# First and second expert products in pairs, and the routing shares in one run per partition

## The diff under test

Five things change together. TensorE makes the first products of two experts, then the second products of the two experts before them, and the lag becomes two experts. VectorE's last routing step writes `cw` in another order, (pair, half of the experts, tile, expert) where it was (pair, tile, expert), in two instructions for a group of whole pairs and four where a single unit is left over. The load of a half of the shares is then one contiguous run of DRAM for every partition (14,336 bytes) where it was eight runs of 1,792 bytes. The rows of the second bias are loaded in the new order, by six transfers where it was one. ScalarE's copy `turn_in` and the place of `turn_out` follow the new order of the products.

```diff
-LAG = 3
+LAG = 2
...
+        b2_last = vx[0:32, 12672:12672 + 256]
...
-                rows = cw_rows[2 * m * UT * E:(2 * m * UT + t) * E, :]\
-                    .rearrange("(o t h r) c -> o h t (r c)", o=1, h=2, r=4)[:, half]
-                sp.dma_start(cw_b[half][:, 0:t * 4 * TP].rearrange("p (t c) -> p t c", t=t), rows.to_broadcast([128, t, 4 * TP]))\
-                  .then_inc(d_cw[half], 16)
+                r0 = 2 * m * UT * E + half * t * 4
+                row = cw_rows[r0:r0 + t * 4, :].rearrange("(o r) c -> o (r c)", o=1)
+                sp.dma_start(cw_b[half][:, 0:t * 4 * TP], row.to_broadcast([128, t * 4 * TP])).then_inc(d_cw[half], 16)
...
-            sp.dma_start(b2_blk, ffn_b2).then_inc(s["d_ffn2"], 16)
+            by_half = ffn_b2.rearrange("(n t h e) c -> n h t e c", n=2, h=2, e=4)
+            for n in range(2):
+                for half in range(2):
+                    r = n * 64 + half * 32
+                    sp.dma_start(b2_blk[r:r + 32, :], by_half[n, half]).then_inc(s["d_ffn2"], 16)
+            for half in range(2):
+                sp.dma_start(b2_last[half * 16:half * 16 + 16, :], by_half[0, half, 0:4, :, 0:256]).then_inc(s["d_ffn2"], 16)
...
-            for k in range(E * NM + LAG):
+            for k in range(0, E * NM + LAG, 2):
                 m, e = k // E, k % E
                 if m < NM:
                     up_product(m, e)
-                if k == 1:
+                    up_product(m, e + 1)
+                if k == 0:
                     turn_weights(1)
                 if k == LAG:
-                    pe.wait_ge(s["d_ffn2"], 32)
+                    pe.wait_ge(s["d_ffn2"], 112)
                     pe.wait_ge(s["g_logit"], 3)
                 if k >= LAG:
                     down_product((k - LAG) // E, (k - LAG) % E)
+                    down_product((k - LAG) // E, (k - LAG) % E + 1)
...
-                if m >= 1 and e == LAG + 1 and m < NM:
+                if 1 <= m < NM and e == LAG:
                     turn_out(m - 1)
...
-                    if m >= 1 and e == LAG - 1:
+                    if m >= 1 and e == 1:
                         turn_in(m - 1)
...
-                    dve.tensor_tensor(cw[:, t0 * E:t1 * E], pb, kp, ALU.mult).then_inc(s["g_cw"], 1)
+                    full = (t1 - t0) // (2 * UT) * 2 * UT * E
+                    for lo, hi, t in ((0, full, 2 * UT), (full, (t1 - t0) * E, UT)):
+                        for half in range(2):
+                            if lo < hi:
+                                src_of = "p (m t h e) -> p m h t e"
+                                a, b = (ap[:, lo:hi].rearrange(src_of, t=t, h=2, e=4)[:, :, half] for ap in (pb, kp))
+                                dst = cw[:, t0 * E + lo:t0 * E + hi].rearrange("p (m h t e) -> p m h t e", h=2, t=t, e=4)[:, :, half]
+                                ins = dve.tensor_tensor(dst, a, b, ALU.mult)
+                    ins.then_inc(s["g_cw"], 1)
```

More of the change, by code:

```diff
@@ L947, in turn_out @@
                 r1 = r0 + t * E
-                pe.matmul(ps[0:TP, 6, 0:t * C], cw_t[r0:r1, m // 2 * TP:(m // 2 + 1) * TP], b2_blk[r0:r1, 0:t * C],
-                          start=True, stop=False)
+                second_bias = b2_blk[r0:r1, :] if t == 2 * UT else b2_last
+                pe.matmul(ps[0:TP, 6, 0:t * C], cw_t[r0:r1, m // 2 * TP:(m // 2 + 1) * TP], second_bias, start=True, stop=False)
                 for n in range(t // 2):
```

## What the kernel has to compute

```python
h = _L0_tok_ref(x, ...)                    # (4, 3136, 64): convolution, sigmoid gate, product
h = jnp.concatenate([h, txt], axis=1)      # (4, 3213, 64)
h = h + _L0_attn_ref(_layernorm(h), ...)
h = h + _L0_ffn_ref(_layernorm(h), ...)

def _L0_ffn_ref(x, gate_w, gate_b, W1, b1, W2, b2):      # D, H, E = 64, 128, 8
    xf = x.reshape(-1, Dd)
    probs = jax.nn.softmax(xf @ gate_w + gate_b, axis=-1)
    top2_vals, top2_idx = jax.lax.top_k(probs, 2)
    cw = zeros((N, Ee)).at[arange(N)[:, None], top2_idx].add(top2_vals)
    def step(acc, params):
        w1, bb1, w2, bb2, we = params
        y = gelu(xf @ w1 + bb1) @ w2 + bb2
        return (acc + we[:, None] * y, None)
    out, _ = jax.lax.scan(step, zeros_like(xf), (W1, b1, W2, b2, cw.T))
```

## Baseline

| | us |
|---|---|
| median of three runs (646.81 to 650.46) | 649.29 |
| the profiled execution's own time | 648.15 |
| its span | 646.3 |
| TensorE matmul busy | 572.3 (89%) |
| VectorE busy | 462.6 (72%) |
| ScalarE busy | 346.2 (54%) |

### Profiler output for the unedited kernel

The page is one execution under the profiler, slowest core; times in us unless marked ns, Lnnn a source line. Parts: engine busy times, 40 slices in busy tenths (PEclk is TensorE's granted clock), DMA queues, the critical chain, the costliest instruction groups (busy, mean ns, idle before and its releaser), DMA issues.

```text
span 646.3 us, 9416 instructions
## 1 busy us (share of the span) xinstructions
PE 572.3 (89%) x3319; PEld 300.5 (46%) x3319; DVE 462.6 (72%) x1139; ACT 346.2 (54%) x762; POOL 38.6 (6%) x63
## 2 busy tenths in 40 slices
PE   5999999999999658874399578899999999999997
PEld 2555555555555333333266478444444444444443
DVE  2776677688888897676599668677776666666663
ACT  2544444477777549702233233666666666666663
POOL 0000000000000000000299200000000000000000
PEclk9999999999999858985599655699999999999999
DMA  8425222322200002000100007288787888877752
GB/s 222 115 68 179 67 68 72 93 65 72 82 21 2 2 9 77 0 5 0 32 1 2 0 2 232 61 266 247 252 253 241 258 248 247 244 242 242 242 186 76
DMA packets 56393, 77.42 MB, mean 120 GB/s; under 512 B 18347, under 2 KB 51912, under 8 KB 56200
## 3 DMA queue, kind: packets, MB, share of 16 engines
q1 hardware_dynamic: 54875, 75.42, 38.3%
q10 hardware_dynamic: 1472, 1.41, 0.8%
HBM read 73.09 MB, written 3.74 MB: 119 GB/s over the span
## 4 chain that ended last, share of the span: by engine, by line
PE 77%; DVE 12%; POOL 5%; ACT 3%; issue 2%; DMA 1%; ACTq 0%; POOLq 0%; DVEq 0%
PE ps L937 16%; PE ps L926 15%; PE ps L630 9%; PE ps L675 9%; PE ps L664 6%; PE ps L813 3%; PE ps L704 3%; POOL work L1238 3%; PE ps L951 2%; PE ps L948 2%; POOL work L1235 2%; PE ps L904 2%; PE ps L895 1%; PE ps L688 1%; PE ps L795 1%
## 5 line engine op out<-in xcount | busy, mean ns | idle before, releaser
L1746 DVE TENSOR_TENSOR vx<-vx 128x448 f32<-128x448 f32 (+1 forms) x240 | 135.6, 606 | 69.5 <-ACT vx L1189 55.7
L1189 ACT ACTIVATE vx<-ps,bias 128x448 f32<-128x448 f32 (+1 forms) x240 | 136.1, 618 | 87.8 <-PE ps L926 86.5
L937 PE MATMUL ps<-vx 128*64 128x448 f32 (+1 forms) x480 | 114.0, 555 | 0.1
L926 PE MATMUL ps<-stack,wts 64*128 64x448 f32 (+1 forms) x720 | 105.7, 401 | 1.9 <-ACT vx L1189 1.9
L1000 ACT ACTIVATE work<-ps,bias 128x448 f32<-128x448 f32 x140 | 78.1, 637 | 39.7 <-PE ps L664 39.6
L926 PEld LDWEIGHTS ps<-stack,wts 64*128 64x128 f32 x720 | 59.6, 190 | 77.5 <-ACT vx L1189 61.1
L1291 DVE TENSOR_TENSOR work<-work,vx 128x448 f32<-128x448 f32 x140 | 79.9, 614 | 19.1 <-ACT work L1000 19.1
L630 PE MATMUL ps<-vx,wts_f 128*64 128x448 f32 x280 | 59.6, 562 | 6.0 <-DMA vx<-in_pair_dram 6.0
L675 PE MATMUL ps<-work,w_sb 128*64 128x448 f32 x280 | 58.8, 550 | 0.0
L937 PEld LDWEIGHTS ps<-vx 128*64 128x64 f32 x480 | 24.0, 135 | 35.6 <-DVE vx L1746 23.2
L1235 POOL TENSOR_TENSOR work<-vx 112x256 f32<-112x256 f32 x29 | 18.0, 622 | 317.6 <-DVE vx L1590 315.7
(11 more groups left out here) (236 smaller groups left out, 840.1 us busy)
## 6 DMA issues: line engine op xcount, KB each, us to landing
vx<-cw_rows SPq DMA_DIRECT2D x28, 1792.0 KB, 8.0
vx<-in_pair_dram SPq DMA_DIRECT2D x27, 291.0 KB, 3.1
vx<-in_pair_dram SPq DMA_DIRECT2D x54, 116.0 KB, 3.5
out_dram<-h SPq DMA_DIRECT2D x28, 112.0 KB
vx<-cw_rows SPq DMA_DIRECT2D x2, 896.0 KB, 5.1
work<-in_table_dram SPq DMA_DIRECT2D x1, 1780.0 KB, 8.7
work<-in_table_dram SPq DMA_DIRECT2D x1, 839.0 KB, 4.5
cw_rows<-stack_f SPq DMA_DIRECT2D x7, 56.0 KB, 1.6
```

Source lines behind the costliest of these rows:

```text
L926: mm = pe.matmul(ps[:, e % 2 * 2 + side, 0:n], w[rows, e * HID:(e + 1) * HID], x[m % 2][rows, 0:n], start=(step == 0), stop=(step == 2))
L937: mm = pe.matmul(ps[side * C:(side + 1) * C, 4 + m % 2, 0:units_of(m) * TU], ew2_sb[:, e * C:(e + 1) * C], act_of(m, e, side), start=(e == ...
L1189: act.activation(act_of(m, e, side), ps[:, e % 2 * 2 + side, 0:units_of(m) * TU], ACT.Gelu, bias=eb1_sb[:, e:e + 1])\
L1746: dve.tensor_tensor(g3d, g3d, shares[:, :, side, e % 4], ALU.mult).then_inc(s["e_gm"], 1)
```

## A guess before measuring

The prediction took TensorE to bound the expert stage: 6.6 us saved on turns, less about 0.5 us at the end and small extra VectorE and DMA issues, about 6 us, giving 643.0 us, range 636 to 651.

## Measured

New time over old: 0.9696, so faster.

The changed kernel takes 629.13 us (median; 628.2 to 631.01) against 649.88 us for the kernel before in the same comparison: a ratio of 0.9696, 95% interval 0.9669 to 0.9723, which is 18.0 to 21.5 us faster. The forecast was 643.0 us with a range of 636 to 651. The direction was right, the gain more than three times as large.

What follows compares the result with a forecast made beforehand.

Steps and rivals of the forecast that it cites:

- what bounds, and the mechanism: Expert stage: TensorE has no real idle time, the change makes half as many turns, and all the saving is on the path.
- the price of a turn: TensorE, read from half-wide tiles at the end: 0.53 us alone against 0.49 us in a row, so about 0.04 us.
- The term for the first product: TensorE's turn to a first product: carries perhaps 0.07 us, making some 0.11 us of turns per expert.
- The saving per expert: TensorE in the expert stage: half as many turns save 0.055 us per expert, 6.6 us over 120 experts.
- loss of 0.5 us at the end: End of the expert stage: two trailing experts give less cover than three, costing about 0.5 us.
- the transfers: Loads of the shares: 8.0 us landing plus 6.8 us held is 14.8 us, TensorE's pair of units; they must not slow.
- The opposite fear: Loads of the shares: long runs land in 8.7 us, TensorE waits 0.7 us in each of 14 pairs, about 656 us.

## Looking back

### Why the prediction was right in direction and wrong in size

**The main cause.** TensorE is the bound of the expert stage, and it loses 0.20 us whenever it turns from second to first products and 0.14 us whenever it turns back. Two experts took 3.42 us before and take 3.08 us now. Over the 56 pairs of experts of full size that is 56 x 0.34 = 19.0 us, and the last, half-wide unit adds about 1 us. Between the starts of the first and the last of all second products lie 640.8 - 412.9 = 227.9 us before and 621.1 - 413.3 = 207.8 us now, 20.1 us less; the spans differ by 646.3 - 627.2 = 19.1 us, the medians by 20.8 us. With the turns put back one by one and everything else of the change left in, the kernel took 649.8 us, as before (ratio 1.0007, interval 0.9994 to 1.002). With the new order of the products alone, on the old layout of the shares, it took 630.33 us (ratio 0.9715, interval 0.9691 to 0.9739; the whole change 0.9696, interval 0.9669 to 0.9723).

**Right: what bounds, and the mechanism.** The forecast said that TensorE bounds the stage, that the change halves its turns, and that each saved turn comes off the path. The busy time, the change with the order put back and the new order alone show all three.

**Wrong: the price of a turn.** The step that failed is the forecast's price of a turn: about 0.04 us, perhaps 0.07 us for a first product, and so 0.055 us saved per expert. It took the cost of a second product without a turn from one line of the profile at the end of the kernel, sixteen matmuls in 2.03 us for four experts, 0.49 us each against 0.53 us alone. That line hid a wait: twelve weight loads came from 639.17 us on, the last four at 640.60 us, after 0.48 us without a load that VectorE ended. Without that wait, as the changed kernel shows, a half-wide second product that follows its own kind takes 0.38 us, and the turn 0.15 us. The term for the first product was a guess that no row of the kernel before showed; it is 0.20 us. To carry the price from half-wide to full tiles was sound: there the turn to a second product costs 0.14 us. The saving per expert is 0.17 us where the forecast had 0.055, and 120 experts make 20 us of it where the forecast had 6.6. The forecast's loss of 0.5 us at the end was of the right order: the last four second products took 2.31 us where they had taken 2.03 us.

**Off in size, and of no effect: the transfers.** The forecast held that a half of the shares (8.0 us to land, 6.8 us in use) took as long as TensorE's pair of units, 14.8 us, so that the gain needed transfers that get no slower. The pair of units was mis-sized: by the issues of the loads it took 15.9 us before and takes 14.5 us after. The new layout made the loads quicker (6.4 us from 7.9) and ended VectorE's waits for them (9.9 us between 440 and 620 us before, none after), but the layout alone, in the kernel before, took 649.58 us (ratio 1.0011, interval 0.9995 to 1.0027): those waits were off the path. The new order on the old layout kept the gain with loads of 7.9 us and 3.5 us of such waits. The opposite fear, long runs that land in 8.7 us, did not come about, so what slower transfers would have cost is not shown.

**What a turn pays for.** In the trace a weight load inside a run of like products starts ahead of its product; the first load after a turn starts together with it. The second product of a pair waits for a semaphore as the first does, and its load still starts ahead (load at 504.85 us, product at 505.23), so the wait alone is not it. Three properties of the turn were changed one at a time in the kernel that turns after every expert. With fp32 operands in both kinds, an expert took 1.86 us for 1.50 us of streaming, so the type is not it. With weights of 64 rows in both kinds, an expert still took 1.71 us, so the height alone is not it. With weights of 128 columns in both, the second product still lost 0.21 us, so the width alone is not it. What was left different each time is the tile of the array, rows x columns: 64 x 128 against 128 x 64, 64 x 64 and 128 x 128. In the last of these runs a transpose with a 112 x 128 weight followed the 128 x 128 products, and its load did run ahead, by 0.37 us. In the routing stage of the kernel before, at a granted clock of 0.50, products with weights of 112 x 128 and 128 x 112 alternate, and there too the load runs ahead at the change of kind (387.44 us for a product at 387.63, 388.07 for one at 388.26). The convolution stage has such a place as well (timeline from 31 us):

```profile
31.05 0.36 PE L664 MATMUL ps<-vxr 64*128 64x448 f32 x1
31.05 0.39 PEld L724 LDWEIGHTS ps<-wts_f 64*128 64x128 f32 x2
31.26 0.33 PE L724 MATMUL ps<-wts_f 64*128 64x64 f32 x2
31.51 0.19 PEld L725 LDWEIGHTS ps<-wts_f 64*64 64x64 f32 x2
31.51 0.32 PE L725 MATMUL ps<-wts_f 64*64 64x64 f32 x2
31.77 0.14 PEld L630 LDWEIGHTS ps<-vx,wts_f 128*64 128x64 f32 x2
31.77 0.60 PE L630 MATMUL ps<-vx,wts_f 128*64 128x448 f32 x2
```

Line 724 has the 64 x 128 tile of line 664 ahead of it, and its load begins 0.21 us before its product; lines 725 and 630 each bring another tile, and their loads begin with the product. The Trainium skill, "TensorEngine Tiling (Array Packing)", section "Key Properties", says that changing the tiling mode, not just the tile, drains TensorE. The traces here agree, and give the price: 0.14 to 0.21 us a change. Short windows of the changed kernel's timeline split it in two:

```profile
505.23 0.54 PE L943 MATMUL ps<-vx 128*64 128x448 f32 x2
505.60 0.55 PE L943 MATMUL ps<-vx 128*64 128x448 f32 x2
506.08 0.47 PE L932 MATMUL ps<-stack,wts 64*128 64x448 f32 x2
506.38 0.57 PE L932 MATMUL ps<-stack,wts 64*128 64x448 f32 x4
506.59 0.57 PE L932 MATMUL ps<-stack,wts 64*128 64x448 f32 x4
```

Like products start 0.37 us apart (505.23, 505.60), but the first of the other kind, and its load, 0.48 us after the last one: about 0.1 us pass before the load begins. The next product of the new kind starts 0.30 us later (506.08, 506.38) where like ones are 0.21 us apart (506.38, 506.59): about 0.1 us more, which the load that did not run ahead may account for. On the way back this second part is 0.43 - 0.37 = 0.06 us (504.42, 504.85), with a weight of 64 columns and not 128; with 128 columns the whole turn back cost 0.21 us and not 0.14. A kernel with both kinds of product in one and the same tile was not tried, so that such a turn would be free is read from these places of the traces and not shown by the time of a run.

### What to carry to other kernels

Where TensorE is busy throughout and alternates products in different tiles of the array, group the products by tile: each change that falls away gave 0.14 to 0.20 us here, and the grouping cost no instruction, only buffers and slack that were there already. Look at the weight-load rows beside the matmul rows: here a load that starts with its product, and not ahead of it, marked a change that is paid for, and the busy share, 40.00 of 40 us before and after, did not show it. Before a line of the timeline is divided by its count, look for a wait inside it; here the load rows of the same stretch gave it away, and missing it was one of two reasons why the forecast of the gain was three times too small.

### What the runs showed of the hardware that was not expected

Reading the same 1,792 KB to 128 partitions took 6.5 us as one run of 14,336 bytes per partition and 8.0 us as eight runs of 1,792 bytes; between 480 and 520 us the changed kernel moved 266 GB/s with the DMA engines 73% busy, and the new order of products on the old runs 275 GB/s at 90%. With the layout alone changed the loads landed in 6.5 us too. So runs longer than 1,792 bytes still made these loads quicker, though not the kernel.
